# Attention rebuilt around one projection stage, q/k stacks in HBM and a shared ring of PSUM banks

**Trace summary.** The page is one execution under the profiler, slowest core; times in us unless marked ns, Lnnn a source line. Parts: engine busy times, 40 slices in busy tenths (PEclk is TensorE's granted clock), DMA queues, the critical chain, the costliest instruction groups (busy, mean ns, idle before and its releaser), DMA issues. The chain is left out here.

```text
span 2082.0 us, 34203 instructions
## 1 busy us (share of the span) xinstructions
PE 1814.8 (87%) x11250; PEld 1252.6 (60%) x11250; DVE 1187.3 (57%) x2084; ACT 741.7 (36%) x1180; POOL 756.0 (36%) x616
## 2 busy tenths in 40 slices
PE   5999999998999999998685899999979999999700
PEld 3644446443644446444354788888879999999600
DVE  4677347663667447773476554555455555555366
ACT  2123521245123521245233212221146666666311
POOL 4101530035100440035253232111067766677475
PEclk7979999899979999799885999999999999999855
DMA  4500022000500013000521110102067777777265
GB/s 139 123 22 6 7 64 67 21 7 12 122 22 7 7 43 87 22 6 7 163 91 52 37 31 15 30 15 57 11 201 240 233 234 245 245 232 232 97 197 171
DMA packets 116550, 188.30 MB, mean 90 GB/s; under 512 B 13648, under 2 KB 73936, under 8 KB 116176
## 3 DMA queue, kind: packets, MB, share of 16 engines
q1 hardware_dynamic: 95360, 130.77, 22.2%
q0 software_dynamic: 12288, 33.60, 5.1%
q10 hardware_dynamic: 8784, 22.42, 2.8%
HBM read 131.63 MB, written 29.69 MB: 77 GB/s over the span
## 5 line engine op out<-in xcount | busy, mean ns | idle before, releaser
L671 DVE TENSOR_REDUCE tops<-mx 128x1 f32<-128x512 f32 (+3 forms) x640 | 371.1, 607 | 136.8 <-PE mx L485 73.4
L630 ACT ACTIVATE probs<-st 128x1024 f32<-128x1024 f32 (+3 forms) x320 | 272.8, 894 | 406.0 <-PE st L504 215.5
L380 POOL TENSOR_TENSOR work<-work,probs 128x1024 f32<-128x1024 f32 (+4 forms) x56 | 184.3, 3291 | 603.9 <-ACT probs L630 602.6
L482 PE MATMUL mx<-stack_k,stack_q 96*128 96x512 f32 (+3 forms) x640 | 280.4, 472 | 8.0 <-DVE tops L671 2.3
L504 PE MATMUL st<-stack_q,stack_k 98*128 98x512 f32 (+3 forms) x640 | 223.0, 421 | 11.4 <-ACT probs L630 10.7
L482 PEld LDWEIGHTS mx<-stack_k,stack_q 96*128 96x128 f32 x640 | 129.1, 204 | 132.6 <-DVE tops L671 94.7
L524 PE MATMUL pv<-probs,v_g 128*32 128x256 f32 (+3 forms) x2176 | 168.7, 401 | 18.0 <-DVE ctx L705 10.1
L504 PEld LDWEIGHTS st<-stack_q,stack_k 98*128 98x128 f32 x640 | 121.5, 202 | 78.8 <-ACT probs L630 45.9
L1446 PE MATMUL e_gu<-e_xgT,e_wg 128*128 128x256 f32 (+1 forms) x1152 | 152.4, 282 | 6.0 <-POOL e_wu L1411 6.0
L1446 PEld LDWEIGHTS e_gu<-e_xgT,e_wg 128*128 128x128 f32 (+1 forms) x1152 | 144.9, 181 | 9.1 <-issue 6.3
L1446 PE MATMUL e_gu<-e_xgT,e_wu 128*128 128x256 f32 (+1 forms) x1152 | 150.3, 279 | 0.0
(11 more groups left out here) (188 smaller groups left out, 2828.1 us busy)
## 6 DMA issues: line engine op xcount, KB each, us to landing
e_wg_raw<-in_w_gate SPq DMA_DIRECT2D x32, 704.0 KB, 4.4
e_wu_raw<-in_w_up SPq DMA_DIRECT2D x32, 704.0 KB, 5.8
y_scratch<-e_y ACTq DMA_DIRECT2D x32, 512.0 KB, 6.3
e_wd_raw<-in_w_down SPq DMA_DIRECT2D x31, 512.0 KB, 4.9
stack_q<-hilo_q SPq DMA_DIRECT2D x96, 128.0 KB, 2.3
stack_k<-hilo_k SPq DMA_DIRECT2D x96, 128.0 KB, 2.4
e_wd_raw<-in_w_down SPq DMA_DIRECT2D x32, 192.0 KB, 6.0
a_x<-in_x SPq DMA_DIRECT2D x16, 256.0 KB, 3.5
```

What stands on the lines that cost most here:

```text
L380: eng.tensor_tensor(own, own, probs[s % 2][:, heads, q0:QC], ALU.add).then_inc(summed[by], 1)
L482: last = pe.matmul(mx[:, use % 2, 0:w], stack[0][j][0:M_ROW, qt * P:(qt + 1) * P], stack[1][j][0:M_ROW, kc * QC:kc * QC + w], start=True, ...
L630: act.activation(probs[s % 2][:, heads, q0:QC], st[:, heads, q0:QC], ACT.Exp, scale=scale).then_inc(exp_done, 1)
L671: dve.tensor_reduce(tops[:, qt, j, kc:kc + 1], mx[:, state["use"] % 2, 0:w], AX.X, ALU.max).then_inc(mx_free, 1)
```

**Timings so far.**

| | us |
|---|---|
| median of 3 runs | 2081.11 (2080.74 to 2082.59) |
| profiled execution, its span | 2082.0 |
| TensorE matmul busy (share of the span) | 1814.8 (87%) |
| VectorE busy | 1187.3 (57%) |
| ScalarE busy | 741.7 (36%) |
| GpSimd busy | 756.0 (36%) |

**Task.**

```
def _L0_attn_ref(x, w_q, w_k, w_v, w_o):          # H = 16 heads of D = 32, T = 2048, C = 512
    q = (x @ w_q.T).reshape(Bc, Tc, H, D).transpose(0, 2, 1, 3)
    k = (x @ w_k.T).reshape(Bc, Tc, H, D).transpose(0, 2, 1, 3)
    v = (x @ w_v.T).reshape(Bc, Tc, H, D).transpose(0, 2, 1, 3)
    q = _rope(q)
    k = _rope(k)
    scores = jnp.einsum('bhqd,bhkd->bhqk', q, k) * SCALE
    tok_mask = _token_mask(Tc)                     # here: causal by blocks of 64 tokens
    scores = jnp.where(tok_mask[None, None], scores, -jnp.inf)
    attn = jax.nn.softmax(scores, axis=-1)
    ctx = jnp.einsum('bhqk,bhkd->bhqd', attn, v)
    ctx = ctx.transpose(0, 2, 1, 3).reshape(Bc, Tc, Cc)
    return ctx @ w_o.T
...
x = x + _layernorm(_L0_attn_ref(_layernorm(x, axis=-1), ...), axis=-1)
x = x + _layernorm(_L0_ffn_ref(_layernorm(x, axis=-1), ...), axis=-1)
```

**Patch.**

- `project` replaces the first stage and the projections in the loop: q, k and v of all heads are computed at once, from x and the weights split into fp32r parts (three fp32r matmuls for each fp32 product). Channels are stored with the four heads of a group interleaved, so that the rotary partner comes by an SBUF-to-SBUF copy of half the partitions instead of a matmul. The split q and k go to HBM; v stays in SBUF for all heads.
- The stacks are read back from HBM, k into two buffers and q chunk by chunk. Sixteen mask rows stand beside the 96 rows of the stack, so that the mask needs no matmul of its own; they too go through HBM, rounded to fp32r.
- All 16 blocks (four groups of four query chunks) form one unrolled order. Scores, maxima and the turned maxima share a ring of six PSUM banks in that order, and the maxima of later blocks are spread between the scores of the present one.
- The exponential takes one head at a time and four probability buffers instead of two. GpSimd alone adds up probabilities, all four heads in one instruction, over every second step of a block except its end.
- The values are copied out of PSUM by ScalarE before they are normalised.

The core of the diff; of removed lines none are shown, since the functions of before stand above.

```diff
+def project(nc, signals, x_dram, identity_dram, weights, cos_dram, sin_dram, score_rows, heads_dram, rows_dram,
+            ident, neg_half, v):
...
+    BANKS, RING = 4, 3
+        w = [m.sb(f"a_w{n}", [P, 2, KC, C], F32R) for n in "qkv"]
...
+        raw, rot = m.sb("a_raw", [P, RING, QC]), m.sb("a_rot", [P, RING, QC])
+        by_cos, roped = m.sb("a_by_cos", [P, 2, QC]), m.sb("a_roped", [P, 2, QC])
+        hilo = m.sb("a_hilo", [P, RING, 2, QC], F32R)
+        tp, qk, vb = m.ps("a_tp", [P, 2, KC, P]), m.ps("a_qk", [P, BANKS, QC]), m.ps("a_v", [P, 2, C])
...
+            def swap_halves(slot):
+                r = slot % RING
+                sp.wait_ge(raw_copied, slot + 1)
+                if slot >= RING:
+                    sp.wait_ge(sin_done, slot - RING + 1)
+                for to in (0, HALF):
+                    sp.dma_start(rot[to:to + HALF, r], raw[HALF - to:P - to, r]).then_inc(rot_in[r], 16)
+            def store_heads(slot):
+                c, (s, g) = slot // NU, UNITS[slot % NU]
+                sp.wait_ge(head_split, slot + 1)
+                for part in range(2):
+                    sp.dma_start(heads_dram["qk"[s]][part, g * P:(g + 1) * P, c * QC:(c + 1) * QC],
+                                 hilo[:, slot % RING, part].bitcast(F32)).then_inc(heads_out[slot % RING], 16)
...
+            for slot in range(N + 2):
+                c, u = divmod(slot, NU)
+                if c + 2 < NQ and u >= NB:
+                    load_x((c + 2) * NB + u - NB)
+                if slot < N:
+                    swap_halves(slot)
+                if slot >= 2:
+                    store_heads(slot - 2)
+                if slot == NG:
+                    load_w(2)
+            for q in range(NQ):
+                if q:
+                    sp.wait_ge(rows_out, 16 * q)
+                sp.dma_start(rows[:], score_rows[:, q * QC:(q + 1) * QC]).then_inc(rows_in, 16)
+                sp.wait_ge(rows_copied, q + 1)
+                sp.dma_start(rows_dram[:, q * QC:(q + 1) * QC], rows_r[:].bitcast(F32)).then_inc(rows_out, 16)
+            sp.wait_ge(rows_out, 16 * NQ)
...
+                pool.wait_ge(raw_copied, slot + 1)
+                if slot >= 2:
+                    pool.wait_ge(roped_done, slot - 1)
+                pool.tensor_tensor(by_cos[:, slot % 2], raw[:, slot % RING], cos[:, c * QC:(c + 1) * QC],
+                                   ALU.mult).then_inc(cos_done, 1)
...
+            def heads(slot):
...
+                for k in range(KC):
+                    for part, (of_w, of_x) in enumerate(PRODUCTS):
+                        last = pe.matmul(qk[:, slot % BANKS], w[s][:, of_w, k, g * P:(g + 1) * P],
+                                         xh[c % 2][:, of_x, k], start=(k == 0 and part == 0),
+                                         stop=(k == KC - 1 and part == 2))
+                last.then_inc(projected, 1)
+            def values(n):
...
+                for k in range(KC):
+                    for part, (of_w, of_x) in enumerate(PRODUCTS):
+                        last = pe.matmul(vb[:, n % 2], xh[c % 2][:, of_x, k, t * P:(t + 1) * P], w[2][:, of_w, k],
+                                         start=(k == 0 and part == 0), stop=(k == KC - 1 and part == 2))
+                last.then_inc(v_projected, 1)
...
+            for n in range(NB):
+                turn(n)
+            for slot in range(N):
+                heads(slot)
+                if tile_of(slot) is not None:
+                    turn(tile_of(slot))
+                if slot % NU == NU - 1:
+                    for t in range(NB):
+                        values(slot // NU * NB + t)
...
+            for slot in range(N):
+                copy_raw(slot)
+                if slot >= 2:
+                    heads_hi(slot - 2)
+                if slot % NU == NU - 1:
+                    for t in range(NB):
+                        copy_values(slot // NU * NB + t)
...
+            for q in range(NQ):
+                act.wait_ge(rows_in, 16 * (q + 1))
+                if q:
+                    act.wait_ge(rows_out, 16 * q)
+                act.copy(rows_r[:], rows[:]).then_inc(rows_copied, 1)
...
+                dve.tensor_tensor(rot[:, r], rot[:, r], sin[:, c * QC:(c + 1) * QC], ALU.mult).then_inc(sin_done, 1)
+                dve.wait_ge(sin_done, slot + 1)
+                dve.wait_ge(cos_done, slot + 1)
+                if slot >= 2:
+                    dve.wait_ge(head_split, slot - 1)
+                dve.tensor_tensor(roped[:, slot % 2], rot[:, r], by_cos[:, slot % 2], ALU.add).then_inc(roped_done, 1)
...
+                dve.wait_ge(head_hi, slot + 1)
+                dve.tensor_tensor(of[:, 1], roped[:, slot % 2], of[:, 0], ALU.subtract).then_inc(head_split, 1)
...
+def attention_order(steps, units, first_step):
...
+        nonlocal n, spent
+        order.append(("max", n))
+        spent += cost[n]
+        if n in last_unit:
+            order.append(("negmax", last_unit.index(n)))
+            waiting.append(last_unit.index(n))
+        n += 1
+    while n <= last_unit[0]:
+        unit()
+    for _ in range(4):
+        unit()
+    order.append(("turn", waiting.pop(0)))
+    while n < last_unit[0] + 1 + BEFORE:
+        unit()
+    for s, (b, i, kt, q0) in enumerate(steps):
+        rate = max((total[last_unit[later]] - spent) / max(1, first_step[later] - TURN_STEPS - s)
+                   for later in range(b + 1, blocks)) if b + 1 < blocks else 0
+        goal = spent + rate
+        turn_now = list(waiting)
+        waiting.clear()
+        for j in range(HG):
+            order.append(("scores", s, j))
+            if j == 1:
+                order.extend(("turn", t) for t in turn_now)
+            while n < len(units) and spent < goal - rate * (HG - 1 - j) / HG - cost[n] / 2:
+                unit()
+        if s:
+            order.append(("values", s - 1))
+            if steps[s - 1][0] != b:
+                order.append(("normalise", steps[s - 1][0]))
+    order.append(("values", len(steps) - 1))
+    order.append(("normalise", blocks - 1))
+    assert n == len(units) and not waiting
     return order
...
+def attention(nc, signals, heads_dram, rows_dram, v, ctx_dram, ident):
+        steps += [(b, i, i, max(0, i - QT * qc) * P) for i in range(QT * (qc + 1))]
...
+    order = attention_order(steps, units, first_step)
+    RING, PROBS, AFTER_ADDS = 6, 4, 4
+    added = [[i for i in range(1, steps_in[b] - AFTER_ADDS, 2)] if qc else [] for b, (g, qc) in enumerate(blocks)]
+    assert all(len(a) != 1 for a in added)
+    for what, *at in order:
+        if what in ("scores", "max", "turn"):
+            key, by = (what, *at), "exp" if what == "scores" else "max"
+            bank = len(bank_of) % RING
+            freed_before[key] = taken_by[bank]
+            uses[by] += 1
+            bank_of[key], use_of[key] = bank, uses[by]
+            taken_by[bank] = (by, uses[by])
...
+        kst = [m.sb(f"k_stack{b}", [P, HG, T], F32R) for b in range(2)]
+        qst = m.sb("q_stack", [P, HG, T], F32R)
+        probs = m.sb("probs", [P, PROBS, HG, QC])
...
+        ring = m.ps("ring", [P, RING, QC])
+        pv, den = m.ps("pv", [P, QC]), m.ps("den", [P, QC])
...
+            to, parts, ready = ((qst, (0, 0, 1), q_in), (kst[g % 2], (0, 1, 0), k_in[g % 2]))[s]
+            cols = slice(c * QC, (c + 1) * QC)
+            for r, part in enumerate(parts):
+                eng.dma_start(to[r * D:(r + 1) * D, :, cols].bitcast(F32),
+                              heads_dram["qk"[s]][part, g * P:(g + 1) * P, cols].rearrange("(e j) t -> e j t", j=HG))\
+                    .then_inc(ready[c], 16)
...
+            for b, (g, qc) in enumerate(blocks):
+                sp.wait_ge(max_rows_set, b + 1)
+                for j in range(HG):
+                    sp.dma_start(qst[MAX_ROW:MAX_ROW + 2, j, qc * QC:(qc + 1) * QC].bitcast(F32),
+                                 max_rows[j * D:j * D + 2, :].bitcast(F32)).then_inc(max_rows_in, 16)
+                if b >= 2:
+                    store_ctx(sp, b - 2)
...
+            pool.memset(ones[:], 1.0).then_inc(ones_set, 1)
+            for b in range(len(blocks)):
+                for at, i in enumerate(added[b][1:]):
+                    s = first_step[b] + i
+                    pool.wait_ge(exp_done, HG * (s + 1))
+                    if at == 0:
+                        if b and sum_blocks(b):
+                            pool.wait_ge(den_done, sum_blocks(b))
+                        so_far = probs[:, (first_step[b] + added[b][0]) % PROBS]
+                    else:
+                        pool.wait_ge(summed, n)
+                        so_far = sums[:]
+                    pool.tensor_tensor(sums[:], so_far, probs[:, s % PROBS], ALU.add).then_inc(summed, 1)
...
+            def bank_free(*key):
+                if freed_before[key]:
+                    by, use = freed_before[key]
+                    pe.wait_ge(exp_done if by == "exp" else max_done, use)
```

(250 more changed lines are left out.)

639 lines of the change are left out of this document (253 added, 386 removed).

**Outcome.** Run time went down by 6.0%.

The kernel after takes 1956.37 us (1954.91 to 1958.48, 4 runs) against 2080.93 us: a ratio of 0.940, 95% interval 0.939 to 0.942. That is 125 us faster, where 181 us were forecast.

The account below looks back on a forecast made before the run. TensorE was taken to bound the kernel up to the residual and norms; stage 200, hand-over 15 and attention 590 us put the output projection near 820 us, the rest untouched: 1900 us, in 1850 to 1975.

Parts of the forecast that it names:

- an output projection at 820 us: End of attention: the output projection starts near 820 us instead of 1001, and all behind it is untouched.
- The projection stage with its serial row copies: Ahead of attention: fp32r projections, loading and splitting before them and four serial row copies behind take some 200 us.
- the 576 matmuls: In the projection stage: 576 fp32r matmuls at 0.231 us each, as in the shared expert, take 133 us.
- The hand-over: Between projections and score loop: the stacks' way through HBM and the first maxima add about 15 us.
- The score loop: Attention: maxima, scores, values, denominators and turns together take 590 us.
- maxima and scores: In the score loop: 1280 at 0.28 us, less for the narrow ones, take about 320 us.
- values: In the score loop: 160 steps at 1.07 us, narrower on the diagonal, take 150 us.
- denominators: In the score loop: on slightly more steps than before, they take 110 us.
- turned maxima: In the score loop: the turns take 10 us.
- one GpSimd sum of the double width: In the score loop: it takes about 6.7 us against 7 us for two steps, so it just fits.
- The strongest other way: Shared ring's fixed order serialises reductions and exponentials, 640 times about 1.2 us; whole about 2150 us; slower: chance 0.05.
- maxima of the next block fill the idle tails of a group: At head-group ends: next-block maxima remove idle tails, such as 1.37 us behind a sum, then 4.00 us of exponentials.

**Why the prediction was right in direction and its gain too large.**

**Main cause of the measured 125 us.** By the traces TensorE's part of the score loop became 114 us shorter with the same scores, maxima and values in it; the projections and all ahead of the first maximum gave only 15 us (244.3 us before, 229.4 after). Two parts of the change carry the loop. The shared ring of six PSUM banks keeps TensorE from waiting for VectorE's 0.61 us reductions: with two banks for maxima and four for scores again, in the same order, the kernel took 2045.3 us, 89 us more, and TensorE's weight loads waited 141.5 us for reductions instead of 57.3. And the 512 mask matmuls went: added again, they cost 37 us (1993.0 us). Spreading the maxima over the steps is worth 15 us beside the ring (1972.2 us without), and 58 us without it (0.983 to 1.011 of the kernel before), since without both the kernel took 2104.3 us.

These prices depend on each other and don't add up to the gain. The 89 us are what the ring is worth within the new order, not its share of the 125 us: the kernel before had an order made for two banks, which no run here repeated, and its weight loads waited 94.7 us for the reductions, 37 us more than after.

```profile
L482 PEld LDWEIGHTS mx<-stack_k,stack_q 96*128 96x128 f32 x640 | 129.1, 204 | 132.6 <-DVE tops L671 94.7
```

The rest of the loop's gain is read from traces only. TensorE leaves the values and denominators for another kind of matmul 158 times instead of 295, which takes 0.11 us each time, some 15 us by estimate. The clock granted to TensorE was 0.92 to 0.93 of full speed over the score loops of the four groups before and 0.96 from the first score to the last denominators after. No run isolates either.

**Where the forecast erred.** It was 1900 us, from an output projection at 820 us; it started at 871.9 us.

- The projection stage with its serial row copies was put at some 200 us; attention began at 205.6 us. The sum was right, its parts less so: the 576 matmuls were put at 133 us and lasted from 15.6 to 174.0 us, 158 us, and what lies ahead of and behind them took 47 us where 67 were left for it. That the two cancel is luck.
- The hand-over was put at 15 us and took 52.9 us, from 205.6 to the first score at 258.5 us. This term is 38 of the 52 us missed. The forecast named no volume and no order for it: some 10 MB moved in that stretch, at 158 to 214 GB/s from 210 us on with all DMA engines busy, and the mask rows that the first maximum waits for, and the maximum rows that the first score waits for, stood among loads for later blocks. With the row copies moved beside the projections and the later loads put behind the first maximum rows the kernel took 1927.6 us, and the first score came 29.6 us earlier: some 18 us from the row copies, net of what they added to the projections, and 11 us from the loads. So some 29 us were avoidable by order alone; the 24 us until the mask rows land remained, and why this load takes so long was not tried.
- The score loop was put at 590 us. The forecast's terms add up to 805 us, and its 820 us has 15 us more that no term names; the output projection's wait for its input, 13 us, is of that size. From the first score to the output projection 613.4 us passed, 600 of them ahead of that wait. Nearly right, but again by parts that cancel: maxima and scores took 359 us where 320 were forecast, values 131 for 150, denominators 103 for 110, turned maxima 6 for 10. As a sum of columns the forecast hid two waits. At two of the group borders ScalarE issues 15 loads itself and starts no exponential for about 9 us each (18.6 us in all), and TensorE waited up to 8.3 us for it; and VectorE stood still behind GpSimd, as told below.
- That one GpSimd sum of the double width fits into two steps held: 4.57 us, less than the 6.7 us of the forecast.
- The strongest other way, a ring that makes each reduction and each exponential end before the next, was the reverse of what happened: the ring is what lets them overlap. Its 2150 us is not the sum of its terms either: 640 times 1.2 us with values, denominators and first stage is 1228 us, and with the 1081 us behind the output projection's start some 2310 us.
- That maxima of the next block fill the idle tails of a group, and that this is a source of the gain, held only weakly. With the maxima bunched again, and so none in the second half of a group, the kernel took 1972.2 us, 15 us more; and TensorE's idle time just before the values, 18.0 us before and 0.2 after, stayed at 0.8 us (first the kernel before, then after, then bunched):

```profile
L524 PE MATMUL pv<-probs,v_g 128*32 128x256 f32 (+3 forms) x2176 | 168.7, 401 | 18.0 <-DVE ctx L705 10.1
```

```profile
L678 PE MATMUL pv<-probs,v 128*32 128x512 f32 (+3 forms) x1280 | 154.7, 556 | 0.2 <-ACT probs L720 0.2
```

```profile
L685 PE MATMUL pv<-probs,v 128*32 128x512 f32 (+3 forms) x1280 | 154.7, 556 | 0.8 <-ACT probs L727 0.8
```

So another part of the change than the order took these waits away: the exponential by single heads, the four probability buffers, the sums on GpSimd alone, or ScalarE's copy of the values (10.1 of the 18.0 us were waits for VectorE's normalisation). No run puts one of these back.

**What to carry to other kernels.**

When one engine fills PSUM for two slower readers, give both one ring of banks in the order of issue: a fixed share of two banks made the filler wait at the third tile of a step until its reader was done with the first, although the mean speeds fitted. This is shown for an order that alternates the two kinds of tile and for one that bunches them, not for one planned around two banks as in the kernel before. Moving work out of a loop into a stage of its own buys nothing until its hand-over is costed: bytes ahead of the first use, in queue order, over the rate that the DMA engines show. And undo the parts of a large change in pairs, since what one part is worth can depend on the other.

**What the hardware showed that was not expected.**

In three of its 16 executions a VectorE cast of 16 columns took 3.69 us instead of 0.175: each time it started 0.87 us into a 4.53 us GpSimd add of two SBUF tiles and ended with it. At the first of them TensorE then waited 2.78 us. The cast's durations over all blocks (min/median/max), and the timeline of one block:

```profile
L764 DVE CAST negmax_hi<-negmax x16: 174/175/3691, 236.8 to 810.3; 128x16 fp32r<-128x16 f32 x16
```

```profile
387.28 4.53 POOL L627 TENSOR_TENSOR sums<-sums,probs 128x2048 f32<-128x2048 f32 x1 [2.00 <-ACT probs L720]
...
388.15 3.69 DVE L764 CAST negmax_hi<-negmax 128x16 fp32r<-128x16 f32 x1
...
392.28 0.64 PE L657 MATMUL ring<-ident,negmax_spread 128*128 128x128 f32 x4 [2.78 <-DVE negmax_spread L769]
```

The cast ends at 391.84 us, 0.03 us after GpSimd's add. The Trainium skill, "SBUF — State Buffer", section "SBUF: two separate sides", says that VectorE (in a two-port mode, or with two SBUF inputs) and GpSimd share one pair of SBUF ports, which whoever starts first holds for its whole instruction; the trace agrees, 4.53 us of one and 3.69 us of the other ending together. Whether this cast, with one input, runs in such a mode no run here shows. The clock granted to TensorE in the next 4.1 us was 0.58 by the windows, between its two levels of 1.2 and 2.4 GHz, after 1.00 before the wait.

The maximum rows, 4 KB a piece, landed 17.7 us after their issue behind full queues, and within 6.6 us with fewer loads ahead. The Trainium skill, "DMA: Bandwidth & Descriptors", section "Queues, rings and completion order", says that SyncE and ScalarE each have one ring on each DMA engine, and that descriptors are consumed in ring order; the trace agrees, 17.7 against 6.6 us.
